# Graph attention scores: destination terms spread by DMA, edges added in VectorE's maximum

**Trace summary.** The page is one execution under the profiler, slowest core; times in us unless marked ns, Lnnn a source line. Parts: engine busy times, 40 slices in busy tenths (PEclk is TensorE's granted clock), DMA queues, the critical chain, the costliest instruction groups (busy, mean ns, idle before and its releaser), DMA issues.

```text
span 1958.1 us, 27273 instructions
## 1 busy us (share of the span) xinstructions
PE 1828.1 (93%) x8971; PEld 1515.7 (77%) x9019; DVE 1243.2 (63%) x3745; ACT 1031.9 (53%) x2542; POOL 835.2 (43%) x1003
## 2 busy tenths in 40 slices
PE   6877699999999999999999999999999999999995
PEld 4655577887878787887888788787888788888884
DVE  4444545575657767565756778565755878667666
ACT  2544445565565566556556556556655644434431
POOL 4211213363354444344344445335436444445554
PEclk8666699999999999999999999999999999999998
DMA  5100000000000001000000001000000000000001
GB/s 212 60 17 7 11 1 1 17 1 7 1 1 17 12 12 49 17 1 6 1 1 1 28 12 49 17 1 7 1 1 1 12 12 22 1 1 1 1 1 43
DMA packets 31019, 32.30 MB, mean 16 GB/s; under 512 B 1288, under 2 KB 29216, under 8 KB 30880
## 3 DMA queue, kind: packets, MB, share of 16 engines
q1 hardware_dynamic: 29328, 27.27, 4.2%
q10 hardware_dynamic: 1424, 3.28, 0.4%
q0 software_dynamic: 128, 0.02, 0.0%
HBM read 22.17 MB, written 8.39 MB: 16 GB/s over the span
## 4 chain that ended last, share of the span: by engine, by line
PE 69%; ACT 19%; issue 6%; DVE 5%; POOL 0%; DMA 0%; ACTq 0%; POOLq 0%; DVEq 0%
PE bank L855 24%; ACT w L548 7%; PE bank L694 7%; PE bank L783 7%; PE bank L696 6%; PE bank L695 6%; PE bank L819 4%; PE bank L771 2%; ACT w L574 2%; ACT L574 2%; PE bank L828 2%; PE bank L740 2%; ACT w L538 2%; ACT L591 2%; PE bank L747 2%
## 5 line engine op out<-in xcount | busy, mean ns | idle before, releaser
L855 PE MATMUL bank<-w,gelu 128*128 128x256 f32 x3072 | 729.7, 380 | 1.2 <-DVE xs L1169 1.0
L855 PEld LDWEIGHTS bank<-w,gelu 128*128 128x128 f32 x3072 | 570.3, 190 | 88.0 <-issue 9.4
L591 ACT ACTIVATE gelu<-bank,bias 128x512 f32<-128x512 f32 x384 | 267.2, 696 | 538.1 <-PE bank L696 537.6
L694 PE MATMUL bank<-nT_hi,w_hi 128*128 128x512 f32 x768 | 361.6, 471 | 18.6 <-ACT gelu L591 17.1
L696 PE MATMUL bank<-nT_hi,w_lo 128*128 128x512 f32 x768 | 303.2, 395 | 0.0
L695 PE MATMUL bank<-nT_lo,w_hi 128*128 128x512 f32 x768 | 302.9, 394 | 0.0
L397 POOL TENSOR_TENSOR rstd_n<-vareps_n,half_neg 128x4 f32<-128x4 f32 x96 | 97.5, 1016 | 341.1 <-DVE vareps_n L1099 341.1
L405 POOL TENSOR_TENSOR xin<-xin,heads_out 128x256 f32<-128x256 f32 (+1 forms) x52 | 46.6, 896 | 455.3 <-DVE heads_out L1086 455.3
L548 ACT ACTIVATE w<-w,top,edged 128x128 f32<-128x128 f32 x512 | 205.1, 493 | 0.0
L421 POOL TENSOR_TENSOR xs<-xs,gamma 128x256 f32<-128x256 f32 x192 | 150.1, 782 | 103.2 <-PE bank L828 102.3
L783 PEld LDWEIGHTS bank<-xh,hT 128*128 128x128 f32 x1024 | 145.6, 211 | 58.2 <-ACT hT L554 34.7
(11 more groups left out here) (117 smaller groups left out, 2598.8 us busy)
## 6 DMA issues: line engine op xcount, KB each, us to landing
xin<-in_x_dram SPq DMA_DIRECT2D x16, 512.0 KB, 4.3
out_dram<-xs SPq DMA_DIRECT2D x16, 512.0 KB, 2.8
adj_in<-in_adj_dram SPq DMA_DIRECT2D x16, 256.0 KB, 3.1
xs<-in_L_gnn_W_dram SPq DMA_DIRECT2D x6, 512.0 KB, 10.5
w<-in_L_gnn_W_dram SPq DMA_DIRECT2D x3, 1024.0 KB, 8.3
attw<-in_L_gnn_attn_w_dram ACTq DMA_DIRECT2D x1, 768.0 KB, 9.4
gamma<-in_L_gnn_g_dram ACTq DMA_DIRECT2D x2, 384.0 KB, 12.5
shift<-in_L_gnn_beta_dram ACTq DMA_DIRECT2D x2, 384.0 KB, 13.3
```

The costliest lines, as they stand in the source:

```text
L591: act.activation(gelu[:, e % RG, :], up_bank[f % 2][:, :], ACT.Gelu, bias=bias1[:, l * FT + f:l * FT + f + 1]).then_inc(s_g, 1)
L694: pe.matmul(dst, a_hi, b_hi, start=first, stop=False)
L855: mm = pe.matmul(half(down_bank[g], g), gelu[:, e % RG, c], w2[:, l, f, :], start=f == 0 and g % 2 == 0, stop=f == FT - 1 and g % 2 == 1)
```

**Starting point.**

- median of 3 runs: 1959.04 us (1956.82 to 1959.08)
- the profiled execution: 1959.86 us, span 1958.1 us
- TensorE matmul busy: 1828.1 us (93%)
- VectorE busy: 1243.2 us (63%)
- ScalarE busy: 1031.9 us (53%)
- GpSimd busy: 835.2 us (43%)
- chain that ended last: PE 69%, ACT 19%, issue 6%, DVE 5%
- HBM read, written: 22.17 MB, 8.39 MB

**Reference program.**

```python
# heads (L0): 8 heads of 32 features
xp = jnp.einsum('bnd,do->bno', x, W_proj)
scores = a_src[:, :, :, None] + a_dst[:, :, None, :] + b_att[None, :, None, None]
scores = jax.nn.leaky_relu(scores, negative_slope=0.2)
scores = jnp.where(mask, scores, NEG_INF)          # mask = adj > 0
att = jax.nn.softmax(scores, axis=-1)
out = jax.nn.relu(jnp.einsum('bhij,bhjk->bhik', att, xh))
x = _layernorm(x + out)
# L1, for each of 3 layers:                          mask = adj + identity > 0
si = x @ attn_w[l, :d]; sj = x @ attn_w[l, d:]
scores = si[:, :, None] + sj[:, None, :] + attn_b[l]
scores = jnp.where(scores >= 0, scores, 0.2 * scores)
attn = jax.nn.softmax(jnp.where(mask, scores, -jnp.inf), axis=-1)
h = layernorm(x + jnp.einsum('bij,bjd->bid', attn, x), g1[l], beta1[l])
ff = jax.nn.gelu(h @ W1[l] + b1[l], approximate=False) @ W2[l] + b2[l]
x = layernorm(h + ff, g2[l], beta2[l])
# at the end
x = _layernorm(x + L1(x))
```

**Modification.** The destination terms no longer go through products with a selection matrix. The terms of a group's eight heads are written to memory as 8 rows of 512, and each row is read back into all 128 partitions of a `w0` buffer; the terms of a unit are written as 512 single elements and read back into all partitions of `w1`. VectorE adds the edges to the terms in the same instruction that takes the row maximum, once for each of the four graphs, in place in `w0` or `w1`, and ScalarE goes on from there. The score products, the transposes of the units' terms, the low parts of the terms and the `keep_warm` matmuls are gone; `edge0` becomes bf16, `w0` has six buffers instead of four, and the loads of adjacency and weights are issued in other places of SyncE's program. The waits on the removed steps go with them, and the maxima are kept with the other sign.

```diff
-    RX, RS, RE0, RE1, RW, RG = 8, 4, 2, 6, 4, 4
+    RX, RS, RE0, RE1, RW, RG = 8, 4, 2, 6, 6, 4
...
-        edge0 = sb("edge0", [P, RE0, G, N], F32R)
+        edge0 = sb("edge0", [P, RE0, G, N], BF16)
...
+        head_terms = nc.dram_tensor("head_terms", [GROUPS, H, NG], F32).ap()
+        unit_terms = nc.dram_tensor("unit_terms", [GROUPS * L, NG], F32).ap()
...
+            def head_terms_out(k):
+
+                sp.wait_ge(s_xb_free, 3 * k + 3)
+                sp.dma_start(head_terms[k], rows0[:, :]).then_inc(s_rows_out, 16)
+
+            def head_terms_in(k, h):
+                n = k * H + h
+                if k == 0:
+                    sp.wait_ge(s_wp_ready, 1)
+                wait(sp, s_hb, n - RW + 1)
+                sp.wait_ge(s_rows_out, 16 * (k + 1))
+                sp.dma_start(w0[:, n % RW, :], all_partitions(head_terms[k, h], NG)).then_inc(s_hd[n % RW], 16)
+
+            def unit_terms_through(k, l):
+                r = rank[k, l]
+                sp.wait_ge(s_sd, (r + 1) * G)
+                sp.dma_start(unit_terms[r].rearrange("(g p) -> p g", g=G), sd[:, r % 2, G:2 * G],
+                             allow_slow_non_contiguous=True)\
+                  .then_inc(s_sd_out, 16)
+                sp.wait_ge(s_sd_out, 16 * (r + 1))
+                wait(sp, s_pT, r)
+                sp.dma_start(w1[:, :], all_partitions(unit_terms[r], NG)).then_inc(s_sd_in, 16)
...
             for j in range(FIRST, LAST + 1):
+                k, xk = early_of(j, 1), early_of(j, 0)
+                if k is not None:
+                    for h in range(RW, H):
+                        head_terms_in(k, h)
+                if unit(j + 2):
+                    unit_terms_through(*unit(j + 2))
+                if xk is not None:
+                    head_terms_out(xk)
+                    for h in range(0, RW):
+                        head_terms_in(xk, h)
...
                 if heads_of(j + 1, 0) is not None:
                     load_x(heads_of(j + 1, 0))
                     load_adj(heads_of(j + 1, 0))
                 if unit(j - 2) and unit(j - 2)[1] == L - 1:
                     store(unit(j - 2)[0])
+                if heads_of(j, 0) is not None:
+                    head_terms_out(heads_of(j, 0))
+                for f in range(FT):
+                    if scored(j + 1, f):
+                        head_terms_in(*scored(j + 1, f))
...
-                    ins = act.activation(w0[:, n % RW, c], score_bank(k, h)[:, c], ACT.Prelu, bias=srcs[:, k % 2, g, h:h + 1],
-                                         alpha=SLOPE)
+                    ins = act.activation(w0[:, n % RW, c], w0[:, n % RW, c], ACT.Prelu,
+                                         bias=srcs[:, k % 2, g, h:h + 1], alpha=SLOPE)
...
-            def dstT_hi(k, l):
-                act.wait_ge(s_sdT, rank[k, l] + 1)
-                act.activation(rows1[0:G, :], T[0:G, 0:P], ACT.Copy).then_inc(s_sdT_hi, 1)
...
-                    ins = act.activation(w1[:, c], T[:, c], ACT.Prelu, bias=sd[:, r % 2, g:g + 1], alpha=SLOPE)
+                    ins = act.activation(w1[:, c], w1[:, c], ACT.Prelu, bias=sd[:, r % 2, g:g + 1], alpha=SLOPE)
...
-            def keep_warm(bank_, n):
...
-            def head_scores(k, h):
...
-                pe.matmul(bank_[:, :], ident_r[:, :], edge0[:, k % RE0, :, :].rearrange("p g n -> p (g n)"),
-                          start=True, stop=False)
-                pe.matmul(bank_[:, :], spread(sel[:, h:h + 1], [KR, P]), rows0[:, :], start=False, stop=True)\
-                  .then_inc(s_hz, 1)
...
-            def turn_dst(k, l):
...
-                pe.transpose(T[0:G, 0:P], sd[:, r % 2, G:2 * G], ident[:, :]).then_inc(s_sdT, 1)
...
-            def scores(k, l):
...
-                pe.matmul(T[:, :], ident_b[:, :], edge1[:, k % RE1, :, :].rearrange("p g n -> p (g n)"),
-                          start=True, stop=False)
-                for g in range(G):
-                    c = slice(g * P, (g + 1) * P)
-                    mm = pe.matmul(T[:, c], spread(sel[:, g:g + 1], [KR, P]), rows1[:, :],
-                                   start=False, stop=g == G - 1)
-                mm.then_inc(s_z, 1)
...
-                            head_scores(xk, h)
...
-            def head_rows_lo(k):
...
+            def masked_max(rows, edges, top):
+                return dve.tensor_tensor_reduce(out=rows, in0=rows, in1=edges, scale=1.0, scalar=LOWEST,
+                                                op0=ALU.add, op1=ALU.max, accum_out=top)
+
             def head_max(k, h):
+
                 n = k * H + h
-                dve.wait_ge(s_hz, n + 1)
-                dve.tensor_reduce(neg_max0[:, h, :], score_bank(k, h)[:, :].rearrange("p (g n) -> p g n", g=G), AX_X,
-                                  ALU.max, negate=True).then_inc(s_hmax, 1)
+                dve.wait_ge(s_hd[n % RW], 16 * (n // RW + 1))
+                dve.wait_ge(s_edge0, k + 1)
+                for g in range(G):
+                    ins = masked_max(w0[:, n % RW, g * P:(g + 1) * P], edge0[:, k % RE0, g, :], max0[:, h, g:g + 1])
+                ins.then_inc(s_hmax, 1)
...
-            def dstT_lo(k, l):
...
             def max_and_shift(k, l):
                 r = rank[k, l]
-                dve.wait_ge(s_z, r + 1)
-                dve.tensor_reduce(neg_max1[:, :], T[:, :].rearrange("p (g n) -> p g n", g=G), AX_X, ALU.max,
-                                  negate=True).then_inc(s_max, 1)
+                dve.wait_ge(s_sd_in, 16 * (r + 1))
+                dve.wait_ge(s_edge1, k + 1)
+                for g in range(G):
+                    ins = masked_max(w1[:, g * P:(g + 1) * P], edge1[:, k % RE1, g, :], max1[:, g:g + 1])
+                ins.then_inc(s_max, 1)
```

More of the change, by code:

```diff
@@ L18 @@
 MASKED = -(2.0 ** 100)
+LOWEST = -(2.0 ** 127)
 NO_EDGE = 2.0 ** 90
@@ L127, in graph_network @@
         ident = sb("ident", [P, P])
-        ident_b = sb("ident_b", [P, P], BF16)
-        ident_r = sb("ident_r", [P, P], F32R)
         off_diag = sb("off_diag", [P, P], BF16)
-        KR = P
-        sel = sb("sel", [KR, H], F32R)
         half_neg = sb("half_neg", [P, G])
@@ L147, in graph_network @@
         srcs = sb("srcs", [P, 2, G, H])
-        rows0 = sb("rows0", [KR, NG], F32R)
+        rows0 = sb("rows0", [H, NG])
         w0 = sb("w0", [P, RW, NG])
         hT = sb("hT", [P, NG])
-        neg_max0 = sb("neg_max0", [P, H, G])
+        max0 = sb("max0", [P, H, G])
         neg0 = sb("neg0", [P, H, G])
@@ L161, in graph_network @@
         sd_waste = sb("sd_waste", [P, 4, D], BF16)
-        rows1 = sb("rows1", [KR, P], F32R)
         w1 = sb("w1", [P, NG])
         pT = sb("pT", [P, NG])
-        neg_max1 = sb("neg_max1", [P, G])
+        max1 = sb("max1", [P, G])
         neg1 = sb("neg1", [P, G])
@@ L190, in graph_network @@
         down_bank = [V0, V0, V1, V1]
-        def score_bank(k, h):
-            return [V0, V1][h % 2] if k < TEAM else Z
         def x_bank(k):
@@ L228, in graph_network @@
         s_hb_free = sem("heads_bank_read")
-        s_rows_hi = sem("head_rows_hi")
         s_proj = sem("projected")
@@ L234, in graph_network @@
         s_ho_free = sem("heads_out_bank_read")
-        s_hz = sem("head_scores_ready")
+        s_rows_out = sem("head_terms_stored")
+        s_hd = [sem(f"head_terms_spread{i}") for i in range(RW)]
+        s_sd_out = sem("unit_terms_stored")
+        s_sd_in = sem("unit_terms_spread")
         s_hmax = sem("head_max")
@@ L245, in graph_network @@
         s_sd = sem("src_dst_ready")
[L246 to L249, removed]
         s_max = sem("max_ready")
@@ L340, in _ @@
             load_x(2)
-            load_w2(0)
             load_x(3)
[L343 to L348, removed]
-            for j in range(FIRST, LAST + 1):
+            for j in range(FIRST, LAST + 1):
+                k, xk = early_of(j, 1), early_of(j, 0)
[8 more added lines that the diff above has]
+                        head_terms_in(xk, h)
+                if xk is not None and 2 <= xk + 1 < TEAM:
+                    load_adj(xk + 1)
+                for b in weight_blocks(j + 1):
+                    if b >= RS:
+                        load_w1(b)
+                if 0 <= j - FIRST - 1 < L:
+                    load_w2(j - FIRST - 1)
                 if heads_of(j + 1, 0) is not None:
@@ L369, in _ @@
             pool.memset(off_diag[:, :], 1.0).then_inc(s_made, 1)
-            pool.memset(f32(sel[:, :]), 0.0).then_inc(s_made, 1)
-            pool.memset(f32(rows0[:, :]), 0.0).then_inc(s_made, 1)
-            pool.memset(f32(rows1[:, :]), 0.0).then_inc(s_made, 1)
             pool.memset(xh[:, :, :, :, KH:HC], 1.0).then_inc(s_made, 1)
-            pool.wait_ge(s_made, 8)
+            pool.wait_ge(s_made, 5)
             pool.affine_select(out=off_diag[:, :], in_=off_diag[:, :], compare_op=ALU.not_equal, fill=0.0,
@@ L378, in edges @@
             def edges(k):
-                wait(pool, s_hz, (k - RE0 + 1) * H)
+                wait(pool, s_hmax, (k - RE0 + 1) * H)
```

(103 more changed lines are left out.)

**Predicted.** TensorE was taken to bind between 330 and 1500 us, until VectorE's order of work binds. 1959 less 135 us freed on TensorE plus 30 us for VectorE's heavier slots, rounded to 1856 us, range 1805 to 1935.

**Outcome.** New time over old: 0.9849, so faster.

| | before | after |
|---|---|---|
| median | 1958.07 us | 1928.19 us (1924.17 to 1933.14) |
| ratio, 95% interval | | 0.9849 (0.9825 to 0.9873) |
| span of the profiled execution | 1958.1 us | 1926.5 us |
| TensorE matmul busy | 1828.1 us | 1727.3 us |
| VectorE busy | 1243.2 us | 1312.1 us |

The kernel became 30 us faster, where 103 us had been forecast. The way was right and the size was not.

The account below looks back on a forecast made before the run.

Parts of the forecast that it names:

- 397 ns for a 128x512 product: Heads on TensorE: price of each score's product with the edges, the second product estimated alike; 65 us for 82 head scores.
- 3.3 us for each slot: TensorE's saving in the 36 slots with heads, about 120 us; the other 12 save about 1.2 us each, 15 us.
- 30 us for VectorE's longer maxima: Loss taken off because VectorE's heavier slots, with a group's end, may bind; four reductions estimated at 1.5 us against 0.69.
- nothing had been counted: Early slots: they lose products and warming matmuls but may slow the rest, so no gain or loss was entered.
- a lower clock as the danger: Early slots: with a granted clock of 0.76 before, losing products and warming matmuls may slow the rest; no size given.
- The way to be slower: Units' four-byte store and spread land late: at 21 us each of 48 slots ends 2.7 us later, 2090 us; slower 0.12.

Follow-up runs that it names:

- all three edits together: Changed kernel with early warming matmuls back plus two more per head, one reduction per maximum without edges, no store of units' terms: 1891.43 us, ratio 0.9655.

**Why the time fell by 30 us and not by 103.**

**The main cause: what leaves TensorE was sized by the length of its rows, and the rows overlap.** The forecast took 397 ns for a 128x512 product and 3.3 us for each slot, 135 us in all. The timeline of TensorE in the kernel before (start, length, instruction) shows the price:

```profile
790.15 0.40 PE L757 MATMUL bank<-edge,ident_r 128*128 128x512 f32 x1
790.38 0.40 PE L759 MATMUL bank<-rows,sel 128*128 128x512 f32 x1
790.62 0.97 PE L783 MATMUL bank<-xh,hT 128*128 128x34 f32 x8
...
793.26 0.75 PE L799 MATMUL bank<-rows,sel 128*128 128x128 f32 x4
793.85 0.45 PE L694 MATMUL bank<-nT_hi,w_hi 128*128 128x512 f32 x1
```

Each product of 512 columns is 0.40 us long, but the next one starts 0.23 to 0.24 us after it. A head's two products delay what follows by 0.47 us (790.15 to 790.62), not 0.79, and the four small products of a unit by 0.59 us. Between the first and the last feed-forward sum, the starts of the removed products lie 70.9 us from the starts that follow them, in sum; the units' product with `edge1`, which has no row, comes on top, by an estimate some 10 us (the first of the four small products starts 0.24 us after the last product of `w` and `gelu`, where 0.03 us is usual). A run with the rest of the change's cost taken away (the edges not added, one reduction for each maximum, no store of the units' terms, matmuls to hold the clock in the early slots) took 1891.4 us and gained 72.1 us between these sums: TensorE was busy for 75.4 us less (1599.3 to 1523.9) and waited for 3.1 us more. So 135 us should have been about 72, and that alone is 63 of the 73 us by which the forecast missed.

The trace could have told it: from 330 to 1500 us the busy times of TensorE's groups sum to 1533 us, while the engine was busy for 1135 us of that stretch. Lengths that sum to more than the engine's busy time are not prices.

The Trainium skill's page "TensorE: Matmul & The Clock Gate", section "Step-by-step: what each phase is for", says that a matmul's drain overlaps the fill of the next, so that the gap of matmuls back to back is about the number of columns in cycles while a single one is longer. The trace agrees that the gap is the shorter of the two, with 0.235 us from start to start beside 0.395 us of length.

**What was given back in the slots was 14 to 23 us, where 30 had been forecast, and half of its reason was missing.** The forecast took off 30 us for VectorE's longer maxima. In the profiled execution of the changed kernel the slots gave back 23.3 us: 48.8 us gained between the sums in place of 72.1. In two runs that put matmuls back ahead of the slots and left the slots as they are, it was 14.6 and 14.3 us. A maximum takes VectorE 1.25 us as the mean of the 176, from the start of its first reduction to the end of its last accumulator, and 0.94 us as the median; 1.5 us had been estimated, and 0.69 us were paid before. (The lengths of its rows overlap too: they sum to 1.8 us.) So the added work was 0.56 us a maximum and not 0.8. But the maxima are one part of a delay of which the transfer is the other. One slot of the changed kernel shows it, on VectorE, then ScalarE, then TensorE:

```profile
543.09 0.29 DVE L974 CUSTOM_DVE_ANT_0 w<-w,edge 128x128 f32<-128x128 f32 x1 [4.87 <-DMA w<-unit_terms]
...
544.38 0.29 DVE L974 CUSTOM_DVE_ANT_0 w<-w,edge 128x128 f32<-128x128 f32 x1
...
545.23 0.08 DVE L974 DVE_READ_ACCUMULATOR2_ANT max<- 128x1 f32 x1
...
545.35 1.28 ACT L559 ACTIVATE w<-w,srcs 128x128 f32<-128x128 f32 x4 [2.85 <-DVE max L974]
546.53 1.26 ACT L582 ACTIVATE w<-w,sd 128x128 f32<-128x128 f32 x4
547.70 0.67 ACT L608 ACTIVATE gelu<-bank,bias 128x512 f32<-128x512 f32 x1
548.27 1.06 ACT L602 ACTIVATE nT_hi<-bank 128x512 fp32r<-128x512 f32 x2
...
548.88 1.29 DVE L963 TENSOR_TENSOR nT_lo<-bank,nT_hi 128x512 fp32r<-128x512 f32 x2 [2.30 <-ACT nT_hi L602]
...
549.72 0.47 PE L707 MATMUL bank<-nT_hi,w_hi 128*128 128x512 f32 x1 [2.22 <-DVE nT_lo L963]
```

VectorE waits 4.87 us for the unit's spread, then does the unit's and a head's maxima (the head's from 544.38 to 545.31 us). ScalarE, whose program has the leaky slopes ahead of the copy of the norm, waits for them, so the high and low parts come late, and TensorE stands still for 2.22 us.

TensorE waits like this in eight of the 30 slots from the fourth to the 34th sum, three or six slots apart, and there the gain is nearly lost: together the eight took 263.7 us before and 263.0 after. They took 252.9 and 253.3 us in the two runs that leave the slots alone, in which the spread landed 0.5 to 2.3 us earlier in each of the eight: in the slot shown 14.0 and 14.2 us after the slot's sum instead of 15.3, and the slot took 31.2 and 31.5 us instead of 32.5. Why the transfers were quicker there isn't shown. With the store taken away alone the eight slots took 245.8 us, with one reduction for each maximum alone 245.9, and with both (and the matmuls of the early slots) 244.3: the delays add up on one chain, and either one less is nearly enough. Over the whole stretch from the fourth to the 34th sum the store alone was worth 15.9 us and the maxima alone 19.5 against the changed kernel's trace, but some 9 us of each also came in the runs that edited neither; against those the two are worth about 7 and 11 us, and both together 12.8.

After some of these waits TensorE was granted 1.2 GHz in place of 2.4 for a few us: behind a wait of 1.87 us, products that start 0.23 us apart before and after are 0.43 us apart.

```profile
658.14 0.47 PE L707 MATMUL bank<-nT_hi,w_hi 128*128 128x512 f32 x1 [1.87 <-DVE nT_lo L963]
658.45 0.40 PE L708 MATMUL bank<-nT_lo,w_hi 128*128 128x512 f32 x1
658.68 0.57 PE L709 MATMUL bank<-nT_hi,w_lo 128*128 128x512 f32 x1
659.05 0.63 PE L707 MATMUL bank<-nT_hi,w_hi 128*128 128x512 f32 x1
659.48 0.63 PE L708 MATMUL bank<-nT_lo,w_hi 128*128 128x512 f32 x1
```

Behind the first slot this is seen five times ahead of the tail, for 17 us in all, in the kernel before not once. In one of the two runs that leave the slots alone it was not seen there either, so it is a part of the 9 us by which they differ.

**The early slots lost 17.1 us, where nothing had been counted.** Some 8 us lie in slot 0. VectorE waits there for a spread that SyncE issues behind the heads' terms and the slow store:

```profile
276.83 0.43 SPq L336 DMA_DIRECT2D unit_terms<-sd  x1
285.03 0.32 SPq L341 DMA_DIRECT2D w<-unit_terms  x1
...
290.32 0.29 DVE L974 CUSTOM_DVE_ANT_0 w<-w,edge 128x128 f32<-128x128 f32 x1 [8.91 <-DMA w<-unit_terms]
```

From the last output of the early heads to the first feed-forward sum it was 42.1 us before and 50.1 us after, 48.8 to 49.5 us in the three other runs that kept the store, and 39.9 and 41.1 us in the two without it: this part is shown. The other 9 us are lost by the end of the early heads (252.3 us before, 261.4 us after, by the start of their last output), and their cause stays open. They are lost early: the third of the 16 outputs of these heads starts at 67.6 us before and 77.7 after, and from there on the outputs stay 6 to 10 us late. The forecast named a lower clock as the danger, but with as many matmuls put back as to have the lower clock for 147 us there (150 before, 195 after the change) these heads ended at 265.6 us. One reduction for each maximum left them at 259.1 us, and all three edits together at 257.6 us. With the store taken away alone they ended at 268.1 us, which took back most of the 10 us that this run won in slot 0: its first sum came 3.5 us earlier. Runs without the spreads of the heads' terms were not made.

**The way to be slower was real, but small.** The forecast feared 21 us for store and spread in series. The two took about 14 us (9.1 us as the median from the store's issue to the spread's, and 4.9 us to land), and VectorE waited for the spread in 20 of the 48 units (total, times, longest):

```profile
DVE w L974 <- DMA w<-unit_terms: 56.7, 20, 8.9
```

In the steady slots the removed store was worth 7 to 16 us between the fourth and the 34th sum, part of the loss and not a reversal.

The sum, by the profiled executions: 72.1 us freed, 23.3 us given back in the slots, 17.1 us lost ahead of them and 0.2 us in the tail are 31.5 us, against 31.6 us between the spans.

**What to carry to other kernels.**

A matmul that leaves a stream of matmuls gives back the time from its start to the next one's start; before its length is used as a price, the lengths of an engine's groups are to be summed and held against the engine's busy time. What is freed on the binding engine is at most that, and it shrinks where another engine's program has, ahead of the operand that the binding engine needs next, a step that a new transfer makes late. So the order of the steps on the engines in between is to be followed, ScalarE here, and not only their busy share. Before a gain in a stretch is put down to an edit, the stretch is to be compared in runs that leave it alone: here it differed by 9 us without an edit.

**What the runs showed of the hardware.**

The same reduction of 128x128 took VectorE two lengths, in one maximum:

```profile
616.71 0.81 DVE L974 CUSTOM_DVE_ANT_0 w<-w,edge 128x128 f32<-128x128 f32 x1
...
617.44 0.28 DVE L974 CUSTOM_DVE_ANT_0 w<-w,edge 128x128 f32<-128x128 f32 x1
```

Of the 704 in the trace, 104 are longer than 0.5 us, and every one of these overlaps an operation of GpSimd (of the other 600, 117 do, so an overlap alone does not lengthen it). The Trainium skill's page "SBUF — State Buffer", section "Who interferes with whom", says that a VectorE instruction with two inputs in SBUF contends with a GpSimd instruction that reads SBUF; the trace agrees, with 0.81 us beside 0.28 us.

The store of a unit's terms, 2 KB as 512 elements of four bytes, held back the spread behind it for 7.9 to 11.2 us. That of a group's heads, 16 KB in eight rows, did so for 1.5 us in 15 of 16 cases. The Trainium skill's page "DMA: Bandwidth & Descriptors", section "Rules for kernel authors", says that a last dimension that isn't contiguous becomes one descriptor for each element. The trace agrees: behind one such store of 512 elements it has 528 packets of four bytes.
